# Normalising attention between two block transposes on VectorE, and giving PSUM banks out job by job

## The chip, the cores and the metric

The program runs on one core of one Trainium2 chip, in one launch. The metric is the device time in microseconds (us), the median of several executions. Five engines work side by side and meet through semaphores: TensorE (PE in the profile; PEld is its loading of weights), VectorE (DVE), ScalarE (ACT), GpSimd (POOL) and SyncE (SP), which issues the transfers. TensorE's products go into PSUM, which the kernel lays out as eight banks of 128 partitions by 512 fp32 numbers; VectorE and ScalarE read them from there.

## The reference

One transformer layer: cross-attention of 16 heads of 16 numbers over a context of 120 tokens, then a gated feed-forward part, each behind a layer norm and with a residual. Shapes: x is 16 x 256 x 256, the context 16 x 120 x 256, the hidden width 768.

```python
def attention(query, key, value, ...):            # query = layernorm(x), key = value = ctx
    Q = (query @ Wq.T + bq).reshape(B, Nq, H, D).transpose(0, 2, 1, 3)
    K, V = the same of key and value
    scores = jnp.einsum('bhqd,bhkd->bhqk', Q, K) * SCALE / temperature
    attn = jax.nn.softmax(scores, axis=-1)
    out = jnp.einsum('bhqk,bhkd->bhqd', attn, V).transpose(0, 2, 1, 3).reshape(B, Nq, C)
    return out @ Wo.T + bo

x = x + attention(layernorm(x), ctx, ctx, ...)
h = silu(x' @ wg.T) * (x' @ wu.T)                 # x' = layernorm(x), weights are integers / 127
x = x + h @ wd.T
```

## The kernel before

The 16 batches are worked on one after the other, but in a pipeline: while the feed-forward part of batch n runs, the attention of n + 1 and the projections of n + 2 run beside it. Nothing decides at run time. Each engine runs through a list of numbered steps, and the table SLOTS says in which step which piece of which batch has its place; so each engine has a fixed order, and semaphores alone make it wait. The table comes from a planner that is not part of the kernel.

One batch goes this way. Products of fp32 exactness are made from a high and a low part, so most things exist twice ("hi", made by ScalarE, and "lo", made by VectorE or GpSimd).

- **normT1, q, k, v**: x is normalised, transposed by TensorE (L826) and multiplied with Wq; Wk and Wv are applied to the context. SyncE copies the rows of q and k into the stacked operands qs and ks.
- **A** (eight jobs, L920): scores with the queries on the partitions, into ps_a, of which there are two banks. **max** (L718, VectorE) takes the row maxima from them. **shift** transposes the maxima, and they go into qs as two more rows.
- **B** (eight jobs, L930): scores with the keys on the partitions, maxima already subtracted, into the single bank ps_b. **exp** (L556, ScalarE) writes probs, a ring of six.
- **pv** (two halves of eight heads, L946): v_one is V beside a column block of ones, 32 columns for each head, so a product of a head gives 16 rows of output and 16 rows that all hold the sum of the exponentials. Four heads lie on the 128 partitions, and a half fills ps_o.
- **pv copy** (L562, ScalarE): each half goes from ps_o into pv_T. **attQ** (L847): TensorE transposes pv_T in two times four products, so that queries are on the partitions. **rsum** (L763) takes the reciprocals of the sums, **att** (L769) multiplies, both on VectorE from PSUM. **attT** (four products, L826): TensorE transposes back. **attT hi** (L518) and **attT lo** (L634) split the result, and **wo** (L807) multiplies it with Wo.
- **x1, normT2, gateup** (six jobs, L814), **tanh** (L566), **gate** and **hid** (L775, L779, VectorE), **hid hi** (L549), **hid lo** (L476, GpSimd; the last of six on VectorE, L742), **down** (two jobs, L814), **y** (L666), store.

The jobs other than A, B and pv share four banks ps_w by a fixed table from the kind of job to the bank:

```python
BANKS = {
    ("normT1", 0): 1, ("q", 0): 1, ("k", 0): 3, ("v", 0): 0, ("shift", 0): 2, ("attQ", 0): 3, ("attQ", 1): 1, ("attT", 0): 3, ("wo", 0): 0,
    ...
```

Before a job, TensorE waits until the bank's previous holder has been read out (emptied[...], the table `before`). A also waits for the max two jobs back, and B for the exp of the job before it.

## Time and profile before

| | us |
|---|---|
| median of 3 runs | 395.52 (394.85 to 396.94) |
| the profiled execution | 392.89 |
| its span, first to last instruction of the program | 390.6 |

| engine | busy us in the span | share |
|---|---|---|
| PE | 370.2 | 95% |
| DVE | 297.1 | 76% |
| ACT | 253.7 | 65% |
| POOL | 153.8 | 39% |

Busy time is the union of an engine's instructions. An instruction's time runs from its start to its end, and the next one may start before that end, so the time an instruction takes up in a full queue is read from one start to the next. The profile names lines of the kernel before (L847), and of each instruction what it writes and reads (ps_w<-ident,pv_T). A wait is given with the engine that ended it. The granted clock is the share of full speed that TensorE had in a stretch.

### The profile page before, as it was taken

Reading aid. Unit: us, or ns where it says so; the run is one execution under the profiler, and the core shown is the slowest. Engines: PE = TensorE matmul, PEld = TensorE weight load, DVE = VectorE, ACT = ScalarE, POOL = GpSimd, SP = SyncE. Lnnn points to the kernel's source line nnn. Section 1 sums busy time; section 2 is a strip of 40 time slices with the busy share of each in tenths; the row PEclk is TensorE's granted clock in tenths of the full one; section 3 lists DMA queues with packets and bytes.
Section 4 is the critical chain, followed back from the end, with each engine's and each line's share of the span. In section 5 each row is a group of like instructions: output and inputs, shape, how many; then the busy total and the mean of one; then the engine's idle time right before and its main releaser. Section 6 shows DMA issues by size and latency. Waiting matters only on the chain.

```text
span 390.6 us, 9920 instructions
## 1 busy us (share of the span) xinstructions
PE 370.2 (95%) x3462; PEld 334.0 (86%) x3462; DVE 297.1 (76%) x734; ACT 253.7 (65%) x564; POOL 153.8 (39%) x282
## 2 busy tenths in 40 slices
PE   6779979999999999999999999999999999999985
PEld 6669858889999899889899998989988989887984
DVE  6877659888887788688778878887877788756753
ACT  3551575887786768566668676767767775775441
POOL 3233122362552463444453356326713240614422
PEclk9685999999999999999999999999999999999997
DMA  7899498557556350916839291828451450000000
GB/s 246 269 152 119 97 158 121 80 89 171 58 92 119 60 108 6 134 39 172 140 73 157 63 168 43 137 40 156 106 110 23 75 120 13 31 29 2 27 29 29
DMA packets 61029, 37.70 MB, mean 97 GB/s; under 512 B 33456, under 2 KB 60336, under 8 KB 60976
## 3 DMA queue, kind: packets, MB, share of 16 engines
q1 hardware_dynamic: 60976, 36.99, 52.5%
q8 instruction: 33, 0.54, 0.6%
q14 instruction: 20, 0.16, 0.2%
HBM read 14.04 MB, written 4.19 MB: 47 GB/s over the span
## 4 chain that ended last, share of the span: by engine, by line
PE 79%; DVE 5%; ACT 4%; issue 4%; DMA 3%; POOL 2%; SPq 1%; POOLq 0%; DVEq 0%; ACTq 0%
PE ps_w L814 31%; PE ps_w L807 11%; PE ps_o L946 7%; PE ps_b L930 7%; PE ps_a L920 7%; PE ps_w L799 5%; PE ps_w L826 5%; PE ps_w L847 3%; DMA ks<-k 1%; PE ps_o L898 1%; DMA x_res<-x 1%; DMA probs<-wkT 1%; ACT probs L556 1%; PE ps_w L833 1%; DVE negmax L718 1%
## 5 line engine op out<-in xcount | busy, mean ns | idle before, releaser
L476 POOL TENSOR_TENSOR hidT<-hid,hidT 128x256 fp32r<-128x256 f32 x80 | 58.3, 736 | 128.6 <-ACT hidT L549 128.3
L814 PE MATMUL ps_w<-xn2T,wg 128*128 128x256 f32 x384 | 100.3, 297 | 0.4 <-DVE k_rest L641 0.2
L556 ACT ACTIVATE probs<-ps_b 120x512 f32<-120x512 f32 x128 | 76.0, 593 | 35.0 <-PE ps_b L930 34.7
L814 PE MATMUL ps_w<-xn2T,wu 128*128 128x256 f32 x384 | 93.9, 279 | 0.0
L718 DVE TENSOR_REDUCE negmax<-ps_a 128x4 f32<-128x480 f32 x128 | 80.9, 649 | 10.6 <-PE ps_a L920 10.4
L814 PEld LDWEIGHTS ps_w<-xn2T,wg 128*128 128x128 f32 x384 | 72.2, 188 | 1.8 <-issue 0.5
L814 PEld LDWEIGHTS ps_w<-xn2T,wu 128*128 128x128 f32 x384 | 72.5, 189 | 0.0
L814 PE MATMUL ps_w<-wd,hidT 128*128 128x256 f32 x384 | 55.8, 293 | 3.8 <-POOL hidT L476 2.2
L775 DVE SCALAR_TENSOR_TENSOR hid<-tanh_g,ps_w 128x256 f32<-128x256 f32 x96 | 39.2, 413 | 19.6 <-ACT tanh_g L566 13.6
L814 PEld LDWEIGHTS ps_w<-wd,hidT 128*128 128x128 f32 x384 | 48.9, 192 | 6.0 <-POOL hidT L476 2.8
L930 PE MATMUL ps_b<-qs,ks 98*120 98x256 bf16 x256 | 50.4, 278 | 3.4 <-issue 1.4
L566 ACT ACTIVATE tanh_g<-ps_w 128x256 f32<-128x256 f32 x96 | 35.9, 380 | 25.0 <-PE ps_w L814 23.1
L549 ACT ACTIVATE hidT<-hid 128x256 fp32r<-128x256 f32 x96 | 38.2, 414 | 14.3 <-DVE hid L779 13.8
L920 PE MATMUL ps_a<-ks,qs 96*128 96x120 bf16 x512 | 45.6, 221 | 1.9 <-DMA ks<-k 1.1
L920 PEld LDWEIGHTS ps_a<-ks,qs 96*128 96x128 bf16 x512 | 31.8, 100 | 8.7 <-DVE negmax L718 3.1
L779 DVE TENSOR_TENSOR hid<-hid,ps_w 128x256 f32<-128x256 f32 x96 | 38.1, 414 | 1.2
L930 PEld LDWEIGHTS ps_b<-qs,ks 98*120 98x120 bf16 x256 | 27.3, 133 | 11.0 <-ACT probs L556 5.9
L946 PE MATMUL ps_o<-probs,v_one 120*32 120x256 f32 x512 | 34.3, 385 | 0.1
L807 PE MATMUL ps_w<-xn1T,wq 128*128 128x256 f32 x192 | 28.7, 303 | 3.4 <-issue 2.4
L807 PEld LDWEIGHTS ps_w<-xn1T,wq 128*128 128x128 f32 x192 | 25.8, 206 | 4.6 <-issue 2.9
L481 POOL TENSOR_TENSOR q<-q_rest,q 128x512 bf16<-128x512 f32 x16 | 20.1, 1255 | 22.8 <-ACT q L535 22.8
L807 PE MATMUL ps_w<-wo,attT 128*128 128x256 f32 x192 | 26.1, 285 | 0.0
(95 smaller groups left out, 600.9 us busy)
## 6 DMA issues: line engine op xcount, KB each, us to landing
qs<-q SPq DMA_DIRECT2D x96, 128.0 KB, 4.5
ks<-k SPq DMA_DIRECT2D x96, 60.0 KB, 3.3
x_tok<-x SPq DMA_DIRECT2D x16, 256.0 KB, 4.5
x_res<-x SPq DMA_DIRECT2D x16, 256.0 KB, 4.4
out<-y SPq DMA_DIRECT2D x16, 256.0 KB, 3.7
ctx_raw<-ctx SPq DMA_DIRECT2D x16, 120.0 KB, 4.3
y<-wgT SPq DMA_DIRECT2D x2, 384.0 KB, 5.7
x<-wuT SPq DMA_DIRECT2D x2, 384.0 KB, 6.8
```

Of the source, the lines that this page charges most:

```text
L476: nc.gpsimd.tensor_tensor(hidT[:, 1, f], hid[:, f % 2], hidT[:, 0, f].bitcast(F32), ALU.subtract).then_inc(hid_lo, 1)
L549: nc.scalar.activation(hidT[:, 0, f], hid[:, f % 2], ACT.Copy).then_inc(hi["hid"], 1)
L556: nc.scalar.activation(probs[0:NKV, e % PROBS], ps_b[0:NKV], ACT.Exp).then_inc(exp_done, 1)
L566: nc.scalar.activation(tanh_g[:, f % 2], bank_of("gateup", f)[:, 0:NQ], ACT.Tanh, scale=DEQ / 2).then_inc(tanh_done, 1)
L718: nc.vector.tensor_reduce(negmax[:, n % RING, qt, h0:h0 + AG], ps_a[ga % 2][:, 0:AG * NKV].rearrange("p (h k) -> p h k", h=AG), AX.X, ALU. ...
L775: nc.vector.scalar_tensor_tensor(hid[:, f % 2], tanh_g[:, f % 2], 1.0, ps[:, 0:NQ], ALU.add, ALU.mult).then_inc(gated_done, 1)
L779: nc.vector.tensor_tensor(hid[:, f % 2], hid[:, f % 2], ps[:, NQ:2 * NQ], ALU.mult).then_inc(emptied["gateup"], 1)
L807: last = nc.tensor.matmul(dst, lhsT, rhs, start=(k == 0 and one is sums[0]), stop=(k == len(one) - 1), skip_group_check=True)
L814: last = nc.tensor.matmul(dst, lhsT, rhs, start=(start and k == 0), stop=(stop and k == len(terms) - 1), skip_group_check=True)
L920: last = nc.tensor.matmul(ps_a[ga % 2][:, k * NKV:(k + 1) * NKV], qs[n % RING][0:KS_ROWS, h0 + k, qt * P:(qt + 1) * P], ks[n % RING][0:KS_ ...
L930: last = nc.tensor.matmul(ps_b[0:NKV, k * NQ:(k + 1) * NQ], ks[n % RING][:, gb * HG + k], qs[n % RING][:, gb * HG + k], start=True, stop=True)
L946: last = nc.tensor.matmul(ps_o[k % HQ * VW:(k % HQ + 1) * VW, k // HQ], v_one[n % RING][:, h], probs[0:NKV, count(n, GROUPS, h // HG) % PR ...
```

## The change

- **Normalisation.** The copy of pv out of PSUM, the transposes attQ and attT on TensorE, and pv_T are gone. In their place stand three block transposes on VectorE: two ("turn") read the two halves of pv from PSUM and write `turned`, in which each block of 32 x 32 is transposed, so that 32 queries of a head are on its 32 partitions; rsum is one reciprocal over 32 columns, att is two products from SBUF, and a third transpose ("back") of att gives att_back, in which the rows are again those of the output and the queries run along the columns. attT hi and lo now read att_back in SBUF. The rows of Wo are laid out to suit.
- **pv** is one run of 16 products, eight heads into ps_o and eight into a bank that it is given; it waits for all eight exp of its batch and for the first turn of the batch before.
- **Banks.** ps_a, ps_b and four ps_w have become seven ps_w. A and B are jobs as the others are, and BANKS now gives a digit to each single job of each batch. Each job waits for the last holder of its bank, whatever kind that was.
- **probs** is a ring of twelve.
- SLOTS and START are new throughout, for all engines and for the transfers.

```diff
 BANKS = {
-    ("normT1", 0): 1, ("q", 0): 1, ("k", 0): 3, ("v", 0): 0, ...
+    "normT1": "3166003631515065",
+    "A": "24521502203425065216355203236612653656253616140260446024253032044560366415536053120043121424266513236203002362302356053322121431",
...
-    PROBS = 6
+    PROBS = 12
...
-        ps_a = [psum(f"ps_a{b}", [P, 512]) for b in range(2)]
-        ps_b = psum("ps_b", [P, 512])
         ps_o = psum("ps_o", [P, HALF // HQ, NQ])
-        ps_w = [psum(f"ps_w{b}", [P, 512]) for b in range(4)]
+        ps_w = [psum(f"ps_w{b}", [P, 512]) for b in range(7)]
...
-                for n, half in due("pv copy", i, 2):
-                    at_least(act, full["attQ"], count(n - 1, QT, QT))
-                    act.wait_ge(pv_done, count(n, 2, half + 1))
-                    nc.scalar.activation(pv_T[:, 2 * half:2 * half + 2], ps_o[:], ACT.Copy).then_inc(pv_copied, 1)
...
-                for n, t in due("rsum", i, QT):
-                    o = bank_of("attQ", t)[:].rearrange("p (h v) -> p h v", v=VW)
-                    dve.wait_ge(full["attQ"], count(n, QT, t + 1))
-                    nc.vector.reciprocal(rsum[:, t], o[:, :, D]).then_inc(rsum_done, 1)
+                for n, half in due("turn", i, 2):
+                    at_least(dve, att_done, count(n - 1, 2, 2))
+                    dve.wait_ge(full["pv"], count(n, 1, 1))
+                    got, done = ((ps_o, turned_first), (bank_of("pv", 0, n), emptied["pv"]))[half]
+                    nc.vector.transpose(turned[:, 2 * half:2 * half + 2].rearrange("p g q v -> p (g q v)"),
+                                        got[:] if half else got[:].rearrange("p g q -> p (g q)")).then_inc(done, 1)
+                for n, _ in due("rsum", i):
+                    dve.wait_ge(turned_first, count(n, 1, 1))
+                    dve.wait_ge(emptied["pv"], count(n, 1, 1))
+                    nc.vector.reciprocal(rsum[:], turned[:, :, :, D]).then_inc(rsum_done, 1)
...
+                    for c in range(CC):
+                        nc.vector.tensor_tensor(att[:, c].rearrange("p q (g d) -> p g q d", d=D), turned[:, 2 * c:2 * c + 2, :, 0:D],
+                                                rsum[:, 2 * c:2 * c + 2].unsqueeze(3).to_broadcast([P, 2, QB, D]), ALU.mult).then_inc(att_done, 1)
+                for n, _ in due("back", i):
+                    at_least(dve, emptied["attT"], count(n - 1, 1, 1))
+                    dve.wait_ge(att_done, count(n, 2, 2))
+                    nc.vector.transpose(flat(att_back), att[:].rearrange("p c q v -> p (c q v)")).then_inc(full["attT"], 1)
...
+                elif kind == "pv":
+                    pe.wait_ge(emptied["B"], count(n, GROUPS, GROUPS))
+                    pe.wait_ge(emptied["v"], count(n, 1, 1))
+                    if n == 0:
+                        pe.wait_ge(wide_set, 1)
+                    at_least(pe, turned_first, count(n - 1, 1, 1))
+                    for h in range(H):
+                        dst = ps_o[:, h // HQ] if h < HALF else ps[:, (h - HALF) // HQ * NQ:((h - HALF) // HQ + 1) * NQ]
+                        last = nc.tensor.matmul(dst[h % HQ * VW:(h % HQ + 1) * VW], v_one[n % RING][:, h],
+                                                probs[0:NKV, count(n, GROUPS, h // HG) % PROBS, h % HG * NQ:(h % HG + 1) * NQ], start=True, stop=True)
```

**TensorE's order.** A row is a run of equal instructions: its line, what it writes and reads, the shape it writes, and how many there are. Before, in the stretch where the attention of batch 0 ends and that of batch 1 is under way:

```order
L847 MATMUL ps_w<-ident,pv_T 128x128 x4
L930 MATMUL ps_b<-qs,ks 120x256 x2
L847 MATMUL ps_w<-ident,pv_T 128x128 x4
L920 MATMUL ps_a<-ks,qs 128x120 x8
L930 MATMUL ps_b<-qs,ks 120x256 x2
L912 TENSOR_LOAD wide_int
L826 MATMUL ps_w<-ident,xn 128x128 x4
L930 MATMUL ps_b<-qs,ks 120x256 x2
L826 MATMUL ps_w<-ident,att 128x128 x4
L920 MATMUL ps_a<-ks,qs 128x120 x8
L930 MATMUL ps_b<-qs,ks 120x256 x2
L946 MATMUL ps_o<-probs,v_one 32x256 x8
```

The two attQ (pv_T), attT (att) and, at the end, one half of pv stand between single jobs of A and B. In the changed kernel (L853 is A, L861 is B, L881 is pv, L816 is v, L824 is q, L843 are transposes of xn, L866 is shift), around the pv of batch 1:

```order
L861 MATMUL ps_w<-qs,ks 120x256 x6
L824 MATMUL ps_w<-xn1T,wq 128x256 x12
L866 MATMUL ps_w<-ident,negmax 16x128 x2
L816 MATMUL ps_w<-wv,ctxT 120x256 x6
L853 MATMUL ps_w<-ks,qs 128x120 x8
L881 MATMUL ps_o<-probs,v_one 32x256 x8
L881 MATMUL ps_w<-probs,v_one 32x256 x8
L853 MATMUL ps_w<-ks,qs 128x120 x4
L843 MATMUL ps_w<-ident,xn 128x128 x4
L853 MATMUL ps_w<-ks,qs 128x120 x8
L861 MATMUL ps_w<-qs,ks 120x256 x10
L853 MATMUL ps_w<-ks,qs 128x120 x4
```

The transposes of pv_T and att are gone, pv is one run, and jobs of B stand three and five in a row (two products each).

**VectorE's order**, in the middle of the program, before:

```order
L666 SCALAR_TENSOR_TENSOR y<-ps_w,x 128x256
L763 RECIPROCAL rsum<-ps_w 128x16
L775 SCALAR_TENSOR_TENSOR hid<-tanh_g,ps_w 128x256
L763 RECIPROCAL rsum<-ps_w 128x16
L769 TENSOR_TENSOR att<-ps_w,rsum 128x256 x2
L779 TENSOR_TENSOR hid<-hid,ps_w 128x256
L718 TENSOR_REDUCE negmax<-ps_a 128x4
L775 SCALAR_TENSOR_TENSOR hid<-tanh_g,ps_w 128x256
L779 TENSOR_TENSOR hid<-hid,ps_w 128x256
L634 TENSOR_TENSOR attT<-ps_w,attT 128x512
```

And in the changed kernel, the same work of one batch (L792 is gate, L796 hid, L726 max, L642 a "lo"):

```order
L772 STREAM_TRANSPOSE turned<-ps_o 128x512
L772 STREAM_TRANSPOSE turned<-ps_w 128x512
L674 SCALAR_TENSOR_TENSOR y<-ps_w,x 128x256
L766 TENSOR_TENSOR v_one<-ps_w,smalls 120x16x16
L777 RECIPROCAL rsum<-turned 128x32
L782 TENSOR_TENSOR att<-turned,rsum 128x2x8x16 x2
L642 TENSOR_TENSOR xn2T<-ps_w,xn2T 128x512
L726 TENSOR_REDUCE negmax<-ps_w 128x4 x2
L674 SCALAR_TENSOR_TENSOR y<-ps_w,x 128x256
L787 STREAM_TRANSPOSE att_back<-att 128x512
L792 SCALAR_TENSOR_TENSOR hid<-tanh_g,ps_w 128x256
L796 TENSOR_TENSOR hid<-hid,ps_w 128x256
```

Three transposes of 128 x 512 have come in, one reciprocal has gone, and between the steps that need each other's result other work stands in most places.

## Rows read from the trace of the kernel before

**Rows 1.** Page, part 1: each engine's busy us, share of the span, instructions.

```profile
PE 370.2 (95%) x3462; PEld 334.0 (86%) x3462; DVE 297.1 (76%) x734; ACT 253.7 (65%) x564; POOL 153.8 (39%) x282
```

**Rows 2.** Stretches: length; PE, PEld, DVE, ACT, POOL busy us; clock, DMA share, GB/s.

```profile
0.00:71.32 71.32, 59.25 (x467) 52.61 (x467) 52.20 (x117) 36.50 (x67) 23.17 (x51) 0.86 0.91 162
71.32:355.81 284.49, 282.82 (x2781) 256.04 (x2780) 225.71 (x571) 203.16 (x463) 120.02 (x215) 1.00 0.49 89
355.81:390.60 34.79, 28.09 (x217) 25.36 (x216) 19.22 (x48) 14.03 (x35) 10.65 (x18) 0.92 0.07 24
```

**Rows 3.** Timeline, PE: second half of pv, batches 1 and 15; start us, us.

```profile
71.32 1.07 PE L946 MATMUL ps_o<-probs,v_one 120*32 120x256 f32 x16
...
355.81 1.07 PE L946 MATMUL ps_o<-probs,v_one 120*32 120x256 f32 x16
```

**Rows 4.** Timeline, PE, steady part: attQ, attT and pv, with their neighbours.

```profile
203.79 0.60 PE L847 MATMUL ps_w<-ident,pv_T 128*128 128x128 f32 x4
204.23 0.38 PE L930 MATMUL ps_b<-qs,ks 98*120 98x256 bf16 x2
204.45 0.60 PE L847 MATMUL ps_w<-ident,pv_T 128*128 128x128 f32 x4
204.81 0.37 PE L814 MATMUL ps_w<-xn2T,wg 128*128 128x256 f32 x1
205.01 0.28 PE L814 MATMUL ps_w<-xn2T,wu 128*128 128x256 f32 x1
...
206.28 0.60 PE L826 MATMUL ps_w<-ident,att 128*128 128x128 f32 x4
...
209.36 1.07 PE L946 MATMUL ps_o<-probs,v_one 120*32 120x256 f32 x16
210.36 0.43 PE L930 MATMUL ps_b<-qs,ks 98*120 98x256 bf16 x2
```

**Rows 5.** Groups by shape: count, busy us, mean ns of one, idle before, releaser.

```profile
L562 ACT ACTIVATE pv_T<-ps_o 128x512 f32<-128x512 f32 x32 | 18.9, 592 | 2.3 <-PE ps_o L946 2.2
L769 DVE TENSOR_TENSOR att<-ps_w,rsum 128x256 f32<-128x256 f32 x32 | 11.3, 393 | 0.0
L634 DVE TENSOR_TENSOR attT<-ps_w,attT 128x512 fp32r<-128x512 f32 x16 | 11.0, 689 | 2.3 <-ACT attT L518 1.8
L763 DVE RECIPROCAL rsum<-ps_w 128x16 f32<-128x16 f32 x32 | 8.1, 257 | 10.1 <-PE ps_w L847 9.3
L611 DVE TENSOR_TENSOR wk<-probs,wk 128x512 fp32r<-128x512 f32 x1 | 1.6, 1648 | 0.0
L609 DVE CAST wk<-probs 128x512 fp32r<-128x512 f32 x1 | 0.4, 429 | 0.6 <-DMA probs<-wkT 0.6
L617 DVE RECIPROCAL smalls<-smalls 128x2 f32<-128x2 f32 x1 | 0.1, 102 | 0.0
```

**Rows 6.** Timeline, DVE, steady part: attT lo and the max behind it.

```profile
207.79 0.69 DVE L634 TENSOR_TENSOR attT<-ps_w,attT 128x512 fp32r<-128x512 f32 x1
208.40 0.65 DVE L718 TENSOR_REDUCE negmax<-ps_a 128x4 f32<-128x480 f32 x1
```

**Rows 7.** Waits of DVE, 71.32 to 355.81: us in total, times, longest.

```profile
DVE hid L775 <- ACT tanh_g L566: 9.9, 18, 1.6
DVE rsum L763 <- PE ps_w L847: 8.8, 13, 1.9
...
DVE negmax L718 <- PE ps_a L920: 5.6, 10, 1.2
DVE y L666 <- PE ps_w L814: 5.3, 8, 1.2
```

**Rows 8.** Chain that ended last, in the start: start us, us.

```profile
3.46 4.24 DMA probs<-wkT
...
24.22 4.57 DMA ks<-k
```

**Rows 9.** Timeline, PE, in the end: attQ of the last batch.

```profile
360.82 1.33 PE L847 MATMUL ps_w<-ident,pv_T 128*128 128x128 f32 x8
```

More of the change, by code:

```diff
@@ L26 @@
+    "shift": "2105514445343335",
+    "B": "16251041113015032142066250340421203025655160523552250632413646065353226105560302034426016254132564014662136411535241024134560132",
+    "pv": "4535405631151415",
+    "wo": "6251361211152661",
+    "normT2": "0154621310620204",
+    "gateup": "341534132603340320314050526433504032604634146456503432105641321460120605065630245034465013500152",
+    "down": "43316204404231523423506550524631",
 }
 PIECES = {
-    "A": 8, "B": 8, "pv": 2, "gateup": 6, "down": 2, "attQ": 2, "exp": 8, "pv copy": 2, "tanh": 6, "hid hi": 6, "max": 8, "y": 2,
@@ L31 @@
-    "rsum": 2, "gate": 6, "hid": 6, "hid lo": 5, "k rows": 3, "q rows": 3,
+    "A": 8, "B": 8, "turn": 2, "gateup": 6, "down": 2, "exp": 8, "tanh": 6, "hid hi": 6, "max": 8, "y": 2,
+    "gate": 6, "hid": 6, "hid lo": 5, "k rows": 3, "q rows": 3,
 }
 PAIRED = ("k", "k hi", "k rest", "k mid", "k third", "load ctx", "ctx hi", "ctx lo")
-LENGTH = {"PE": 592, "ACT": 507, "DVE": 613, "POOL": 161, "SP": 179}
-JOB_KINDS = ("k", "normT1", "q", "v", "shift", "attQ", "attT", "wo", "normT2", "gateup", "down")
+LENGTH = {"PE": 528, "ACT": 475, "DVE": 645, "POOL": 161, "SP": 179}
@@ L40 @@
+JOB_KINDS = ("A", "B", "k", "normT1", "q", "v", "shift", "pv", "wo", "normT2", "gateup", "down")
 START = {
-    "warm": "0 1 2 3 4 5 6 8 11 12 35 36 37 40 41 43",
-    "squares": "17 18 21 22 23 27",
-    "sum": "45",
-    "read": "74",
-    "int hi": "3 8 9",
-    "v ones": "0",
-    "ones row": "3 20 54",
+    "warm": "0 1 2 3 4 6 7 8 9 13 14 15 36 38 39 40",
+    "squares": "17 19 20 22 32 34",
+    "sum": "47",
+    "read": "59",
+    "int hi": "2 5 8",
+    "ones row": "0 2 35",
+    "v ones": "1",
@@ L328, in build @@
         gint_hi, gint_lo = sem("gint_hi"), sem("gint_lo")
-        full = {k: sem(f"{k}_full") for k in ("shift", "normT2", "down", "gateup", "normT1", "q", "attQ", "attT", "k", "v", "wo")}
-        a_full, b_full, pv_done = sem("a_full"), sem("b_full"), sem("pv_done")
+        full = {k: sem(f"{k}_full") for k in ("A", "B", "shift", "normT2", "down", "gateup", "normT1", "q", "pv", "attT", "k", "v", "wo")}
         hi = {k: sem(f"{k}_hi") for k in ("shift", "normT2", "normT1", "q", "attT", "k", "ctx", "hid")}
@@ L360, in build @@
         for step in range(LENGTH["PE"]):
+            if step in start("warm"):
+                before["warm", step] = holder.pop(6, None)
             for kind, idx, n, bank in jobs_at(step):
@@ L839, in job @@
                     last = transposes(ps, xn2)
-                elif kind == "attT":
-                    pe.wait_ge(emptied["attQ"], count(n, QT, QT))
-                    last = transposes(ps, att)
-                elif kind == "attQ":
-                    if idx == 0:
-                        pe.wait_ge(pv_copied, count(n, 2, 2))
-                    for k in range(PV):
-                        last = nc.tensor.transpose(ps[:, k * P:(k + 1) * P], pv_T[:, k, idx * P:(idx + 1) * P], ident[:])
+                elif kind == "pv":
[8 more added lines that the diff above has]
+                                                probs[0:NKV, count(n, GROUPS, h // HG) % PROBS, h % HG * NQ:(h % HG + 1) * NQ], start=True, stop=True)
                 elif kind == "q":
@@ L936, in step @@
                     job(kind, idx, n, ps_w[bank])
-                for n, half in due("pv", i, 2):
-                    pe.wait_ge(exp_done, count(n, GROUPS, (half + 1) * GROUPS // 2))
-                    if half == 0:
-                        pe.wait_ge(emptied["v"], count(n, 1, 1))
-                    if half == 0 and n == 0:
-                        pe.wait_ge(wide_set, 1)
-                    at_least(pe, pv_copied, count(n, 2, half))
-                    for k in range(HALF):
-                        h = half * HALF + k
-                        last = nc.tensor.matmul(ps_o[k % HQ * VW:(k % HQ + 1) * VW, k // HQ], v_one[n % RING][:, h],
-                                                probs[0:NKV, count(n, GROUPS, h // HG) % PROBS, h % HG * NQ:(h % HG + 1) * NQ], start=True, stop=True)
-                    last.then_inc(pv_done, 1)
             steps("PE", step)
```

150 lines of the change are left out of this document (74 added, 76 removed), and 173 rows, old and new, of the table SLOTS.

## The prediction, made before the changed kernel ran

> **What bounds the kernel now.** The engines' busy times come first [rows 1]: TensorE is busy for 370.2 of 390.6 us, VectorE for 297.1. A share over the whole span mixes three stages, so the second look is at stretches [rows 2], cut at the second half of pv of batch 1 and of batch 15 [rows 3]. Between the two lie 14 batches in 284.49 us, 20.32 us each. There TensorE is busy for 282.82 us, all but 1.7 us, at the full clock (1.00). The reader is to see that this stage is TensorE's. Busy time alone would not prove it, since products overlap; the starts do [rows 4]: four transposes are followed by the next product 0.36 to 0.44 us later, with no hole between groups. VectorE is busy for 225.71 us of the stage, 16.12 a batch, and idle for 58.8, 4.20 a batch. Start (71.32 us) and end (34.79 us) are full of waits and are looked at apart.
>
> **What the change takes from TensorE.** Of each batch 12 transposes go: two attQ of four and one attT of four [rows 4]. A group of four takes 0.44 us up to the next start (203.79 to 204.23) or 0.36 (204.45 to 204.81), and in the second case the product behind it holds the place for 0.20 us (204.81 to 205.01), a little long for its form; so 0.44 for each group, 1.32 us a batch. pv in one run is worth little: each half takes 1.00 us (209.36 to 210.36), and only one entry into another form of product can be saved. Nothing to 0.1 us; I take 0.08, what the change of form cost just above. Together 1.40 us a batch, and **if TensorE stays the bound** a batch takes 18.92.
>
> **What it gives to VectorE.** Three transposes of 128 x 512 a batch, an operation that the trace of before does not have. The nearest rows of the same size [rows 5]: attT lo, 512 columns from PSUM, 0.689 us; the plain cast of 512 columns in SBUF, 0.429; the dearest operation on 512 columns, wk in the start, 1.648. I take 0.69, since two of the three read PSUM as attT lo does, and keep 0.43 and 1.65 for the range. In a full queue such an operation takes up less than its duration: attT lo starts at 207.79 and the max behind it at 208.40, 0.61 us for 0.69 [rows 6]. Three times 0.61 is 1.83. The reciprocals: two of 16 columns at 0.257 go, one of 32 comes. From 2 columns (0.102) to 16 (0.257) a column costs 0.011 us, so 32 columns take some 0.43; less than the 0.51 that go, but it waits for both turns to end, so I count nothing gained. att stays two products of 256 columns, from SBUF in place of PSUM, 0.393 before; I put 0.05 a batch on its new strides. Sum: 1.88 us a batch, **18.00 in place of 16.12**.
>
> The Trainium skill has a price for such a transpose (VectorE: DVE Perf Modes, "The three transpose paths"): 311 ns for 128 x 128 in bf16; carried on to 512 columns at that page's 0.96 GHz and one column a cycle, an estimate by that page, this is 0.71 us, and the sum would be 1.94 in place of 1.88. No run here shows it yet.
>
> **The other engines.** ScalarE loses two copies a batch at 0.592 us [rows 5]; it was busy for 203.16 of 284.49 us in the steady stage, so this is worth nothing by itself. Its exp no longer waits for half of pv (the ring of twelve). GpSimd does what it did. The larger ring and Wo's layout cost nothing in the loop.
>
> **What now waits for what.** At 18.92 us a batch VectorE would have 0.92 us of idle time left where it had 4.20. Of those 4.20 us, 19.7 us in 14 batches, or 1.41 each, ended with TensorE (rsum, max and y [rows 7]); these shrink when VectorE is the later of the two, and the wait for attQ has no place any more. The other 2.79 are mostly round trips over ScalarE and GpSimd, such as gate waiting for tanh [rows 7]. VectorE runs in a fixed order, so a wait at its head holds up everything behind it: max, gate, hid and the "lo" parts, which empty the banks. TensorE's next job then waits for its bank, with all later products queued behind it. With a bank for each job this coupling is wider: 31.5 jobs a batch share seven banks, so a bank comes round after 7/31.5 of a batch, some 4.3 us, where ps_a came round in 5.1 (two banks, eight jobs) and ps_w in 4.7 (four banks, 17.5 jobs); only B gains, from 2.5. pv also waits for the exp of all eight B, and everything on TensorE stands behind it.
>
> How much of the 2.79 stays is the number that I can't read. None of it can stay beyond 0.92 if TensorE is to be full; all of it would make 20.79 a batch. A wait for a round trip vanishes where VectorE has other work queued in front of it, and now it has 1.88 us more of that in each batch. I take half, 1.40: **19.40 us a batch**, 0.92 less than before, 12.9 us over 14 batches.
>
> **Start and end.** In the end the last batch's 12 transposes still stand in TensorE's row (eight of them at 360.82 [rows 9]), and of the chain behind pv the copy and two transposes on TensorE go and three transposes on VectorE come: 0.59 + 0.88 + 0.44 against 3 x 0.69 is about even for the chain, 1.3 us less for TensorE, which is busy in 28.09 of 34.79 us there [rows 2]. I take 1.3. In the start SyncE's row is new: wv goes ahead of the second x and the third x behind the weights, so that wk has as many transfers of 256 KB in front of it as before, and the chain over wk and the rows of k [rows 8] keeps its length; wo goes ahead of the integer weights. Zero, with 2 us to either side.
>
> **The forecast.** 12.9 + 1.3 = 14.2 us off the profiled execution's 392.89 (2.3 of it around the span) gives 378.7. That execution was 2.6 us under the median of the runs, so the median comes to **381.3 us**.
>
> **Rivals.**
>
> *TensorE stays full.* The waits fit into 0.92 us; then 1.40 x 14 + 1.3 = 20.9 us go, 374.6. For it: before, TensorE lost 1.7 us in 284. Against it: VectorE would be at 95% in a fixed order, and it was at 79%. The low price of a transpose, 0.43 us, leads here too (17.2 us of work a batch).
>
> *The waits stay.* VectorE's round trips don't shrink: 18.00 + 2.79 = 20.79 a batch, 0.47 more than before, which gives 395.5 + 6.6 - 1.3 = 401; with 2.3 of them left there is no change. For it: the chain turn, rsum, att, back, attT lo is all on one engine now and has ScalarE in the middle, and banks come round faster. Against it: a third of the idle time had TensorE as its cause.
>
> *The transpose is dear, and the kernel slower.* One mechanism, in the steady stage: at 1.65 us each [rows 5] three take 4.71 us of VectorE's row, 20.88 a batch, with 1.40 of waits 22.28; 1.96 x 14 = 27.4 us more and 1.3 less, 421.6. It decides from 1.00 us for a transpose: 16.12 + 0.05 + 3 x 0.92 + 1.40 = 20.32. For it: no row shows fp32 through this path. Against it: the only 512 columns above 0.70 are one instruction in the start.
>
> *The transposes don't overlap with their neighbours.* Three times 0.69, 2.07 in place of 1.83, 19.64 us a batch: 9.5 + 1.3 off, 384.7. In the rows all neighbours overlap by some 0.08 us [rows 6], but a transpose may have to gather its block first.
> The Trainium skill says so of every VectorE operation (VectorE: DVE Perf Modes, "The DRAIN you can't avoid"): the next one starts when the pipe has run empty. By that rule attT lo and max would not overlap as they do here [rows 6]; the trace disagrees for those, and the same page lets an operation that is not held start earlier.
>
> **Chances.** Forecast 0.46, TensorE full 0.20, no overlap 0.05, waits stay 0.18 (0.02 of it still faster, 0.10 no change, 0.06 slower), dear transpose 0.11. About 0.5% is what a measurement of this kernel can tell from no change, 393.5 to 397.5. So faster 0.73, same 0.10, slower 0.17. The range runs from TensorE full with a start 2 us better, 372, to just above no change, 398; below it I leave 0.04, above it the dear transpose and the worst of the waits, 0.15.
>
> **What would show it.** Right: 19 to 20 us from one pv to the next between batches 1 and 15; VectorE busy for some 18 us of each; a transpose of 0.65 to 0.75 us with the next start 0.08 earlier; TensorE with holes of some 0.5 us a batch that end with VectorE. TensorE without holes there speaks for the first rival; VectorE idle for over 2 us a batch with ScalarE as the releaser for the second; transposes of 1 us and more for the third. Wrong in another way: a start or an end that differs by more than 3 us, or holes on TensorE that end with ScalarE's exp at pv.

## The result, and the profile after

The changed kernel takes **378.36 us** (377.89 to 378.56) against 395.19 (394.32 to 396.94) for the kernel before on the same chip: ratio 0.9567, 95% interval 0.9532 to 0.9602. Forecast were 381.3 us, in a range of 372 to 398. Its profiled execution took 378.51 us, with a span of 376.0.

Stretches of the profile after, cut where pv of batch 1 and of batch 15 begins (length; busy us and count of PE, PEld, DVE, ACT, POOL; clock, DMA share, GB/s):

```profile
0.00:71.02 71.02, 55.54 (x435) 50.82 (x435) 54.86 (x118) 34.22 (x64) 25.27 (x51) 0.86 0.93 171
71.02:341.79 270.77, 264.14 (x2619) 240.43 (x2617) 251.31 (x595) 187.40 (x435) 123.47 (x212) 1.00 0.48 91
341.79:376.00 34.21, 26.57 (x221) 24.25 (x220) 21.05 (x54) 13.84 (x35) 10.90 (x20) 0.92 0.07 25
```

Set these beside [rows 2]. The 14 batches of the middle take 19.34 us each in place of 20.32: 13.7 us, which is nearly all of the gain; start and end give 0.3 and 0.6. How the gain falls on the three stages depends on the cut, though: before, pv comes in two halves, and the first half of batches 1 and 15 starts at 62.98 and 352.19; cut there, the middle of before is 289.21 us, 20.66 a batch, and the start is shorter by 8. TensorE is busy for 18.87 us a batch and has holes (time without a product) of 0.47 (0.12 before). VectorE is busy for 17.95 (16.12 before) and idle for 1.39 (4.20 before). So the work of one engine grew by more than that of the other shrank, and time is gained all the same because two thirds of VectorE's idle time went.

What VectorE's new work costs, groups by shape of the profile after (columns as in [rows 5]):

```profile
L782 DVE TENSOR_TENSOR att<-turned,rsum 128x256 f32<-128x256 f32 x32 | 17.2, 579 | 0.5
L642 DVE TENSOR_TENSOR attT<-att_back,attT 128x512 fp32r<-128x512 f32 x16 | 11.8, 740 | 1.6 <-ACT attT L530 1.6
L772 DVE STREAM_TRANSPOSE turned<-ps_o 128x512 f32<-128x512 f32 x16 | 11.3, 707 | 0.3 <-PE ps_w L881 0.3
L787 DVE STREAM_TRANSPOSE att_back<-att 128x512 f32<-128x512 f32 x16 | 11.3, 703 | 0.4
...
L772 DVE STREAM_TRANSPOSE turned<-ps_w 128x512 f32<-128x512 f32 x16 | 10.8, 677 | 0.0
...
L777 DVE RECIPROCAL rsum<-turned 128x32 f32<-128x32 f32 x16 | 5.5, 344 | 0.4
```

A transpose takes 0.68 to 0.71 us, as attT lo did in [rows 5]. att is the surprise: 579 ns in place of 393 for the same 256 columns. Timeline of VectorE behind the pv of batch 7 (start us, us):

```profile
193.46 0.70 DVE L772 STREAM_TRANSPOSE turned<-ps_o 128x512 f32<-128x512 f32 x1
194.09 0.67 DVE L772 STREAM_TRANSPOSE turned<-ps_w 128x512 f32<-128x512 f32 x1
194.69 0.38 DVE L674 SCALAR_TENSOR_TENSOR y<-ps_w,x 128x256 f32<-128x256 f32 x1
195.57 0.43 DVE L766 TENSOR_TENSOR v_one<-ps_w,smalls 120x256 f32<-120x256 f32 x1 [0.50 <-PE ps_w L816]
195.91 0.34 DVE L777 RECIPROCAL rsum<-turned 128x32 f32<-128x32 f32 x1
196.35 0.76 DVE L782 TENSOR_TENSOR att<-turned,rsum 128x256 f32<-128x256 f32 x2
197.03 0.68 DVE L642 TENSOR_TENSOR xn2T<-ps_w,xn2T 128x512 fp32r<-128x512 f32 x1
197.63 1.21 DVE L726 TENSOR_REDUCE negmax<-ps_w 128x4 f32<-128x480 f32 x2
198.76 0.41 DVE L674 SCALAR_TENSOR_TENSOR y<-ps_w,x 128x256 f32<-128x256 f32 x1
199.09 0.70 DVE L787 STREAM_TRANSPOSE att_back<-att 128x512 f32<-128x512 f32 x1
```

Two things are to be seen. A transpose of 0.70 us takes up 0.63 (193.46 to 194.09). And the new operations don't stand in one piece: y, v out, xn2T lo, two max and another y, on which TensorE's banks or its next jobs wait, stand between them.

### The profile page after: what moved, and what is told of

Read it like the earlier page. It is cut to its first block, busy times and chain, and to the rows that moved or that the text cites. A ratio compares the mean times of both kernels' runs of the same rounds, so it can differ in the third digit from the quotient of the medians.

```text
span 376.0 us, 9527 instructions
## 1 busy us (share of the span) xinstructions
PE 346.3 (92%) x3270; PEld 315.5 (84%) x3270; DVE 327.2 (87%) x766; ACT 235.5 (63%) x532; POOL 159.6 (42%) x282
## 4 chain that ended last, share of the span: by engine, by line
PE 50%; DVE 27%; issue 8%; ACT 6%; SPq 3%; DMA 3%; POOL 0%; DVEq 0%; ACTq 0%
PE ps_w L831 19%; PE ps_w L824 11%; PE ps_w L861 6%; DVE negmax L726 5%; PE ps_w L853 4%; PE ps_o L881 3%; PE ps_w L816 3%; SPq L424 2%; DVE hid L792 2%; PE ps_w L881 2%; DVE hid L796 2%; DMA qs<-shiftT 2%; DVE att L782 2%; PE ps_w L843 2%; DVE stats L655 2%
## 5 line engine op out<-in xcount | busy, mean ns | idle before, releaser
L488 POOL TENSOR_TENSOR hidT<-hid,hidT 128x256 fp32r<-128x256 f32 x80 | 59.7, 753 | 103.1 <-ACT hidT L561 102.4
L831 PE MATMUL ps_w<-xn2T,wg 128*128 128x256 f32 x384 | 98.7, 295 | 1.8 <-DVE xn2T L642 1.6
L726 DVE TENSOR_REDUCE negmax<-ps_w 128x4 f32<-128x480 f32 x128 | 78.7, 645 | 5.0 <-PE ps_w L853 4.7
L568 ACT ACTIVATE probs<-ps_w 120x512 f32<-120x512 f32 x128 | 71.1, 600 | 17.9 <-PE ps_w L861 17.7
L831 PE MATMUL ps_w<-wd,hidT 128*128 128x256 f32 x384 | 51.9, 288 | 2.7 <-DVE turned L772 1.5
L792 DVE SCALAR_TENSOR_TENSOR hid<-tanh_g,ps_w 128x256 f32<-128x256 f32 x96 | 38.8, 413 | 10.0 <-ACT tanh_g L574 7.4
L853 PE MATMUL ps_w<-ks,qs 96*128 96x120 bf16 x512 | 43.2, 221 | 3.7 <-DVE q_rest L649 1.8
L861 PE MATMUL ps_w<-qs,ks 98*120 98x256 bf16 x256 | 41.7, 280 | 4.9 <-DMA qs<-shiftT 3.3
L853 PEld LDWEIGHTS ps_w<-ks,qs 96*128 96x128 bf16 x512 | 32.0, 100 | 9.9 <-DVE negmax L726 2.9
L796 DVE TENSOR_TENSOR hid<-hid,ps_w 128x256 f32<-128x256 f32 x96 | 38.3, 413 | 1.3
L861 PEld LDWEIGHTS ps_w<-qs,ks 98*120 98x120 bf16 x256 | 28.8, 135 | 8.2 <-issue 3.5
L493 POOL TENSOR_TENSOR q<-q_rest,q 128x512 bf16<-128x512 f32 x16 | 19.3, 1208 | 36.4 <-ACT q L547 36.4
L824 PE MATMUL ps_w<-xn1T,wq 128*128 128x256 f32 x192 | 28.9, 304 | 4.3 <-DVE xn1T L642 4.2
L824 PEld LDWEIGHTS ps_w<-xn1T,wq 128*128 128x128 f32 x192 | 25.9, 205 | 5.6 <-issue 3.4
L824 PE MATMUL ps_w<-wo,attT 128*128 128x256 f32 x192 | 26.7, 289 | 2.1 <-DVE attT L642 1.8
L478 POOL TENSOR_TENSOR vareps<-meanvar,eps_col 128x2 f32<-128x2 f32 x32 | 8.7, 272 | 43.3 <-DVE meanvar L662 43.3
```

What stands on the lines that cost most here:

```text
L488: nc.gpsimd.tensor_tensor(hidT[:, 1, f], hid[:, f % 2], hidT[:, 0, f].bitcast(F32), ALU.subtract).then_inc(hid_lo, 1)
L493: nc.gpsimd.tensor_tensor(t[:, 2], rest[:], t[:, 1], ALU.subtract).then_inc(lowest[kind], 1)
L568: nc.scalar.activation(probs[0:NKV, e % PROBS], bank_of("B", gb, n)[0:NKV], ACT.Exp).then_inc(emptied["B"], 1)
L726: nc.vector.tensor_reduce(negmax[:, n % RING, qt, h0:h0 + AG], bank_of("A", ga, n)[:, 0:AG * NKV].rearrange("p (h k) -> p h k", h=AG), AX. ...
L792: nc.vector.scalar_tensor_tensor(hid[:, f % 2], tanh_g[:, f % 2], 1.0, ps[:, 0:NQ], ALU.add, ALU.mult).then_inc(gated_done, 1)
L796: nc.vector.tensor_tensor(hid[:, f % 2], hid[:, f % 2], ps[:, NQ:2 * NQ], ALU.mult).then_inc(emptied["gateup"], 1)
```

## Which engine sets the pace

Three runs change the work of one engine by a known amount. The first gives TensorE its transposes back:

```diff
                 elif kind == "q":
                     pe.wait_ge(emptied["normT1"], count(n, 1, 1))
+                    idle(ps)
...
+            def idle(ps):
+                for k in range(4):
+                    nc.tensor.transpose(ps[:, k * P:(k + 1) * P], ident[:], ident[:])
```

The call stands at the head of normT2 and wo too.

> The changed kernel with TensorE's twelve transposes put back as idle work: four of the identity at the head of the jobs q, normT2 and wo, each into the job's own bank, after its waits and before its products. VectorE's work is that of the changed kernel. TensorE is busy for 18.87 of 19.34 us a batch in the stage between the pv of batch 1 and of batch 15; twelve transposes at 0.11 us are 1.32 us more. Theory (the transposes taken from TensorE are what pays; both engines are nearly full): 20.2 us of work a batch and some 0.2 to 0.5 of holes, 20.4 to 20.7 a batch, 15 to 19 us more plus 1 in the end: 394 to 398 us, back where the kernel before stands. Rival (VectorE sets the pace and TensorE's holes give way): TensorE can only be filled up, 20.2 a batch, 12 us more: about 390. Second rival (the transposes were cheaper than I counted): under 388.

It took 393.6 us (392.59 to 395.15), ratio to the kernel before on the same chip 0.998 (0.995 to 1.002); all ratios below are taken in this way. The second leaves the third transpose out:

```diff
-                    nc.vector.transpose(flat(att_back), att[:].rearrange("p c q v -> p (c q v)")).then_inc(full["attT"], 1)
```

> The changed kernel without the third block transpose: att goes to attT hi and lo as it is, so attention's output is in the wrong places (that part of the computation is left out). VectorE has one transpose, 0.60 to 0.63 us a batch, less to do, and the chain behind pv is shorter by one step. Theory (both engines are nearly full, TensorE has 0.47 us of holes a batch and VectorE is the one that makes them): 0.2 to 0.47 us a batch less, 3 to 6.5 us over 14 batches, and up to 0.7 in the end: 371.5 to 375.5 us. Rival (TensorE alone is the bound): 377.5 to 378.4. Rival (VectorE alone is the bound): all of 0.63 a batch, 9 us: 369.

It took 374.59 us, ratio 0.948 (0.942 to 0.955). The third adds one:

```diff
+                    if half:
+                        nc.vector.transpose(spare[:], got[:])
                     nc.vector.transpose(turned[:, 2 * half:2 * half + 2].rearrange("p g q v -> p (g q v)"),
```

> The changed kernel with a fourth block transpose on VectorE: the half of pv in the given bank is transposed once more, into a tile that nobody reads, ahead of its own turn. 0.60 us of work a batch more on VectorE, which is idle for 1.39 us of 19.34. Theory (VectorE's remaining waits are round trips that its queue doesn't hide, so what is added is paid for in part): 0.3 to 0.6 us a batch, 4 to 9 us: 382.5 to 387.5 us. Rival (TensorE is the bound and VectorE's idle time takes it up): 378.4 to 380.

It took 382.68 us, ratio 0.970 (0.963 to 0.978). The middle stretches of the three, in this order, cut like the one above:

```profile
72.87:356.29 283.42, 278.89 (x2775) 256.50 (x2773) 252.95 (x595) 187.45 (x435) 123.16 (x212) 1.00 0.45 87
```

```profile
72.28:340.46 268.18, 263.40 (x2618) 240.62 (x2616) 243.78 (x581) 187.64 (x435) 122.77 (x212) 1.00 0.48 91
```

```profile
70.69:346.61 275.92, 267.11 (x2618) 241.24 (x2616) 259.51 (x609) 187.90 (x435) 123.66 (x212) 1.00 0.46 89
```

Busy time and length divided by 14: twelve transposes on TensorE are 1.05 us of its busy time and cost 0.90 us of time. 0.54 us less on VectorE gives 0.18; 0.59 us more costs 0.37. So TensorE sets the pace, and VectorE has the larger part in TensorE's holes: 0.34 us a batch with one transpose less, 0.47 as changed, 0.63 with one more. These figures come from one profiled execution each; by the medians the second run gains 3.8 us and the third loses 4.3, and the interval of the second overlaps that of the changed kernel (0.953 to 0.960). What ended TensorE's waits in the middle of the changed kernel (us in total, times, longest), the longest two rows:

```profile
PE ps_w L824 <- DVE attT L642: 1.5, 3, 0.7
PE ps_w L861 <- DMA qs<-shiftT: 1.5, 2, 1.0
```

Of the 6.1 us in all such rows 4.2 ended with VectorE, and 1.5 with a transfer. With its transposes back TensorE has 0.32 of holes and VectorE 2.18 of idle time, and the gain is gone. My theory held in the second and the third run; the first came out between theory (394) and rival (390), just under the theory's range, because holes closed in part.

## The move alone, in the old order

The kernel before with the new normalisation, everything else in its place; VectorE transposes ScalarE's copy pv_T in the steps of rsum, and multiplies and transposes back in the step of att:

```diff
                 for n, t in due("rsum", i, QT):
...
-                    nc.vector.reciprocal(rsum[:, t], o[:, :, D]).then_inc(rsum_done, 1)
+                    nc.vector.transpose(turned[:, 2 * t:2 * t + 2].rearrange("p g q v -> p (g q v)"),
+                                        pv_T[:, 2 * t:2 * t + 2].rearrange("p g q -> p (g q)")).then_inc(turned_done, 1)
+                    if t == 1:
+                        dve.wait_ge(turned_done, count(n, 2, 2))
+                        nc.vector.reciprocal(rsum[:], turned[:, :, :, D]).then_inc(rsum_done, 1)
...
-                elif kind == "attT":
...
-                elif kind == "attQ":
```

> The kernel before with the new normalisation alone: its order on every engine, its fixed banks, its ring of six probs and pv in two halves with ScalarE's copy into pv_T stay; TensorE's transposes attQ and attT are gone, and VectorE transposes pv_T twice, multiplies and transposes back, in the steps in which rsum and att stood. TensorE has 1.32 us a batch less to do (18.9), VectorE 1.9 to 2.3 more (18.0 to 18.4). Theory (the move of the work is what pays, but the old order was laid out for TensorE as the bound, so some of VectorE's round trips stay): 19.6 to 20.1 us a batch, 382 to 390 us. Rival (order and banks are not needed for the gain): 378 to 381. Rival (without the new order the waits of VectorE take the gain): 392 to 402.

It took **430.41 us**, ratio 1.083 (1.071 to 1.096): outside everything that I had written down. Then the same with banks given job by job, and the order still the old one:

```diff
-        def bank_of(kind, idx):
-            return ps_w[BANKS[kind, idx]]
+        def bank_of(kind, idx, n):
+            return ps_w[bank_number(kind, idx, n)]
...
-                    at_least(pe, exp_done, count(n, GROUPS, gb))
+                    held("B", gb, n)
```

> The kernel before with the new normalisation, as in the run of it alone (430.4 us), and now its banks given job by job too: A, B and the other jobs share seven banks, and each job takes the one that was free the longest in that run's trace. The order on all engines stays that of the kernel before. In the run of the normalisation alone TensorE stood still for 33 us between the pv of batch 1 and 15, 18.0 of it in B waiting for the exp that empties the one bank of B, 8.7 in gateup waiting for hid, 4.1 in A waiting for max; and its granted clock was 0.96 there. Theory (the old order puts VectorE's three transposes where others wait, and banks only choose who waits): 415 to 432 us. Rival (the single bank of B and the fixed banks turn VectorE's lateness into TensorE's holes; without them the work moved pays off): 380 to 400. Between 400 and 415 both have a share.

423.66 us, ratio 1.075 (1.068 to 1.081), in the range of the theory that banks only choose who waits. Banks alone give back 7 of the 52 us that lie between 430 and the changed kernel, and even these are not clear of noise, since the two intervals overlap. Middle stretches of the two (from the second half of pv of batch 1 to that of batch 15), the normalisation alone first:

```profile
76.61:391.22 314.61, 281.35 (x2613) 246.84 (x2612) 259.27 (x599) 202.67 (x463) 122.87 (x215) 0.96 0.44 80
```

```profile
74.97:381.51 306.54, 276.48 (x2613) 243.30 (x2612) 258.10 (x599) 200.94 (x462) 122.23 (x213) 0.97 0.45 83
```

VectorE works 18.52 us a batch, and its idle time stayed: 3.95, where it was 4.20 [rows 2]. 18.52 + 3.95 = 22.47 us, and there is the rival "the waits stay", with all of VectorE's idle time and not only the 2.79 that I had counted. TensorE has holes of 2.38 us a batch; it is busy for 20.10, hardly less than before (20.20), although twelve transposes went. The granted clock says why: 0.96, not 1.00. (In the trace that leaves the third transpose out, below, the clock is at 0.97, and nearly the same number of products takes 0.29 us a batch less.) One hole, from the trace of the normalisation alone, first VectorE (start us, us):

```profile
194.59 0.42 DVE L783 SCALAR_TENSOR_TENSOR hid<-tanh_g,ps_w 128x256 f32<-128x256 f32 x1
194.93 0.70 DVE L765 STREAM_TRANSPOSE turned<-pv_T 128x512 f32<-128x512 f32 x1
195.67 0.35 DVE L769 RECIPROCAL rsum<-turned 128x32 f32<-128x32 f32 x1
196.13 1.20 DVE L774 TENSOR_TENSOR att<-turned,rsum 128x256 f32<-128x256 f32 x2
197.43 0.71 DVE L778 STREAM_TRANSPOSE att_back<-att 128x512 f32<-128x512 f32 x1
198.07 0.38 DVE L787 TENSOR_TENSOR hid<-hid,ps_w 128x256 f32<-128x256 f32 x1
```

then TensorE:

```profile
196.33 0.28 PE L822 MATMUL ps_w<-xn2T,wu 128*128 128x256 f32 x1
196.45 0.39 PE L920 MATMUL ps_a<-ks,qs 96*128 96x120 bf16 x4
199.50 0.43 PE L930 MATMUL ps_b<-qs,ks 98*120 98x256 bf16 x2 [2.66 <-ACT probs L558]
...
200.62 0.41 PE L822 MATMUL ps_w<-xn2T,wu 128*128 128x256 f32 x1
```

and the stretches around the next such hole (222.10 to 224.80):

```profile
215.00:220.00 5.00, 5.00 (x48) 4.89 (x45) 3.74 (x11) 2.20 (x5) 1.50 (x5) 1.00 0.51 123
220.00:225.00 5.00, 2.31 (x24) 2.06 (x23) 4.72 (x10) 2.20 (x6) 1.83 (x2) 0.89 1.09 137
225.00:230.00 5.00, 5.00 (x33) 3.46 (x33) 3.52 (x8) 2.91 (x8) 1.52 (x3) 0.50 0.91 169
```

Between a gate (194.59) and its hid (198.07) VectorE runs through the last turn, rsum, att and the third transpose. ScalarE's hid hi waits for that hid, behind it in ScalarE's row stands the exp that empties the bank of B, and TensorE stands still for 2.66 us. Some us behind the hole run at a lower granted clock: a product there takes 0.41 us where it took 0.28, and in the 5 us behind the second hole the clock is at 0.50, the lower of its two levels (1.2 of 2.4 GHz). Such a hole is paid for twice. Not every hole is: in this trace the five of 2.7 to 3.5 us between batches 1 and 15 were each followed by 5 us at a mean clock of 0.50 to 0.66, and of the eight of 1.4 to 1.8 us one was (0.66), while seven were followed by 1.00.

Is it that one place? Seven hid were moved ahead of these operations, right behind their gate; nothing else changed:

```diff
-    "hid": "89 92 ... 128 134 ... 273 276 ... 311 314 ... 348 351 ... 386 389 ... 423 426 ...",
+    "hid": "83 92 ... 123 134 ... 270 276 ... 308 314 ... 345 351 ... 383 389 ... 420 426 ...",
```

> The kernel before with the new normalisation alone (430.4 us), with one edit in VectorE's order: in seven batches (1, 2, 6 to 10) a hid stood behind the last turn, rsum, att and the third transpose, while its gate stood ahead of them; there hid now comes right behind its gate. Work and all other places are the same. In the trace of the kernel with the normalisation alone TensorE has one hole a batch that begins while att runs; in batches 6 to 10 it is 2.7 to 3.5 us long, ends with the exp that empties B's bank, and ScalarE's hid hi, which stands ahead of that exp, waits for that very hid (2.8 us in batch 6). After each of these holes the granted clock is at 0.50 to 0.74 for some us. Theory (the place of the new operations in VectorE's row makes the holes, and the holes lower the clock): of the five long holes, 15 us, most go, and with them the lower clock behind them: 405 to 416 us. Rival (VectorE is late by its load; what isn't held by hid is held by max or the next gate): 424 to 431.

434.39 us, ratio 1.103 (1.099 to 1.108). My theory fell: its runs lie from 428.48 to 436.09, those without the edit from 424.87 to 431.26, so nothing was gained, and the median is above the rival's range too. Waits of TensorE from 76 to 392 us (us in total, times, longest), then two without the edit, from 76.6 to 391.2:

```profile
PE ps_a L918 <- DVE negmax L718: 12.1, 9, 3.0
PE ps_b L928 <- ACT probs L556: 8.8, 5, 4.0
PE ps_w L820 <- DVE hid L785: 6.5, 5, 1.8
PE ps_o L944 <- ACT probs L556: 5.3, 4, 1.3
```

```profile
PE ps_b L930 <- ACT probs L558: 18.0, 8, 3.5
PE ps_a L920 <- DVE negmax L720: 4.1, 5, 1.8
```

The edit halved ScalarE's wait for hid (16.3 us in place of 32.4), but the hole went on to whatever stood behind the same operations: A waits for max, and ScalarE's attT hi for the third transpose (20.7 us in place of 6.6), with exp behind it. TensorE's holes stayed at 35 us in all (33 without the edit). Two runs with more and with less work in this order, by the edits of the first and the second run above:

> The kernel before with the new normalisation alone (430.4 us), and TensorE's twelve transposes back as idle work, four at the head of q, normT2 and wo, as in the first experiment. There they cost 1.04 us of busy time and 0.90 us of time a batch; here TensorE has holes of 2.4 us a batch, and its granted clock was 0.96. Theory (VectorE's fixed order sets the pace in the old order, TensorE has time to spare): up to 6 us more, 428 to 437. Rival (TensorE, made slow by its lower clock, sets the pace): all of the work at that clock, 17 us more or above: 445 to 452. If the clock rises to 0.98 or above because TensorE rests less, the time may fall below 428.

444.55 us, ratio 1.123 (1.116 to 1.130): in the middle 0.96 us a batch for 1.02 of busy time that TensorE's twelve transposes add, between theory and rival, nearer the rival.

> The kernel before with the new normalisation alone (430.4 us), less its third transpose: att goes to attT hi and lo as it is, so attention's output is in the wrong places (that part of the computation is left out). In the new order the same edit took 0.54 us a batch from VectorE's work and 0.18 from the time between pv and pv. Theory (in the old order VectorE's idle time of 3.95 us a batch is waits that stay whatever it has to do, so its work counts in full): 0.54 to 0.7 us a batch, 8 to 11 us: 419 to 423. Rival (TensorE's holes and clock count, as in the new order): 2 to 5 us, 425 to 429. If the holes close and the clock comes back to 1.00 the gain is larger than VectorE's work: below 415.

411.38 us, ratio 1.048 (1.042 to 1.054), below both ranges, where I had put the case that the holes close. The middle stretches of the two:

```profile
80.23:408.21 327.98, 295.65 (x2765) 263.54 (x2764) 260.45 (x598) 204.12 (x463) 122.45 (x214) 0.95 0.42 77
```

```profile
73.39:374.86 301.47, 277.25 (x2614) 243.52 (x2613) 249.92 (x585) 202.38 (x463) 123.03 (x215) 0.97 0.46 84
```

In the second 0.67 us less on VectorE gives 0.94 us a batch: 0.65 because the holes shrink from 2.38 to 1.73, and 0.29 because TensorE takes less time for its products, with the clock at 0.97. Start and end give 3 us each besides. So in the old order work counts nearly in full on TensorE, and on VectorE more than in full, since holes cost clock; in the new order VectorE's counts for a third to two thirds. Between 423.66 and 378.36 us lie the new order of all engines, and with it what it brings along: pv in one run, the ring of twelve, and no copy of pv. TensorE's longest waits in the middle of the run at 423.66 us:

```profile
PE ps_w L837 <- DVE hid L802: 9.4, 5, 2.3
PE ps_w L830 <- DVE attT L651: 8.1, 6, 3.3
```

Of its 30 us of holes 24 ended with VectorE and 5 with exp; in the rows of waits no exp waited for pv to give up its place in the ring of six, and no operation of VectorE waited for ScalarE's copy. That speaks for the order as the main part, against the ring and the copy, but no run separates them, and which places of the order do it stays open. The new order with banks fixed by kind was not tried, nor the new order with the old normalisation.

## Why att takes long, and a shorter time than that of both kernels

In the changed kernel att reads `turned` and `rsum`, both in SBUF; before, one of its inputs was in PSUM. The long ones stand beside GpSimd; timeline of VectorE and GpSimd after, from 237.5 us:

```profile
237.72 1.16 POOL L493 TENSOR_TENSOR q<-q_rest,q 128x512 bf16<-128x512 f32 x1 [4.12 <-ACT q L547]
238.05 1.89 DVE L782 TENSOR_TENSOR att<-turned,rsum 128x256 f32<-128x256 f32 x2
238.84 1.60 POOL L512 TENSOR_TENSOR x_res<-x_res,smalls 128x256 f32<-128x256 f32 x2
```

The two att take 1.89 us where they took 0.76 at 196.35. The first lasts until GpSimd's operation on q (L493) has ended (238.88) and 0.28 us longer; so does each of the ten long ones, beside this operation or one on x_res or ctxT. attT lo, which also reads two tiles in SBUF, shows the same with 512 columns: the five long ones of sixteen last until GpSimd's operation has ended and 0.55 us longer, twice as much for twice the columns. Where VectorE was first, it was not held: an attT lo from 263.03 took 0.69 us, and GpSimd's hid lo that began at 263.38 took 0.94 where the mean is 0.75. The test moves rsum alone, into PSUM:

```diff
-        rsum = sb("rsum", [P, H // HQ, QB])
+        rsum = ps_o[:, 0, 0:H // HQ * QB].rearrange("p (g q) -> p g q", q=QB)
...
-                    at_least(pe, turned_first, count(n - 1, 1, 1))
+                    at_least(pe, att_done, count(n - 1, 2, 2))
```

> The changed kernel with one tile moved: rsum is written into ps_o, in PSUM, so that att reads one input from SBUF and one from PSUM; pv waits for att of the batch before in place of its first turn. In the changed kernel att has two SBUF inputs and takes 0.42 us at the median but 0.58 at the mean and up to 1.45, and the long ones are those beside which an operation of GpSimd runs: each is as long as that operation still runs, and 0.28 us. Theory (VectorE is held while GpSimd's operation on SBUF runs, if both of VectorE's inputs lie in SBUF): all att at 0.40 to 0.45 us, 0.3 us a batch less on VectorE, of which a third to a half shows in the time: 1.5 to 2.5 us less, 376 to 377. Rival (the long ones come from something else, as the strides of the operands): att stays at 0.58 and the time at 378.

374.8 us (374.47 to 376.25), ratio 0.950 (0.944 to 0.955). att, all instructions of the changed kernel and then of this one (ns min/median/max, first and last start):

```profile
L782 DVE TENSOR_TENSOR att<-turned,rsum x32: 406/420/1451, 54.5 to 346.2; 128x256 f32<-128x256 f32 x32
```

```profile
L782 DVE TENSOR_TENSOR att<-turned,ps_o x32: 402/414/422, 55.2 to 343.9; 128x256 f32<-128x256 f32 x32
```

No att is over 0.422 us any more, also where GpSimd's operation on q runs beside it from end to end. The theory of what holds att is shown. What it is worth in time is less sure: the medians differ by 3.6 us, more than the 1.5 to 2.5 that I gave it, and no run of one kernel reaches those of the other (376.25 at most, 377.89 at least), but the two ratios' intervals overlap; between batches 1 and 15 the traces differ by 2.1 us. The Trainium skill has the rule (SBUF — State Buffer, "Who interferes with whom"): a VectorE instruction with two SBUF inputs contends with a GpSimd instruction that reads SBUF, and one with at most one SBUF input, outside VectorE's 2-port modes, doesn't. The traces agree in both halves. The third transpose into PSUM as well:

```diff
-        att_back = sb("att_back", [P, CC, NQ])
+        att_back = ps_o
```

> The kernel with rsum in PSUM (374.8 us), and the third transpose writes into ps_o too, over rsum, so that attT lo has one input in PSUM and one in SBUF; pv waits for attT lo of the batch before. Of the sixteen attT lo the longest took 1.16 us beside GpSimd, the median 0.685. Theory (one input in PSUM frees VectorE of GpSimd): all attT lo at 0.68 to 0.70 us, under 0.1 us a batch: 0 to 1 us less, 373.8 to 374.8. Rival (a transpose or ScalarE's attT hi is slower on PSUM, or pv comes to wait for attT lo): 375 or more.

**374.11 us** (372.12 to 376.7), ratio 0.949 (0.945 to 0.953): the lowest of all, and in the theory's range. attT lo takes 672 to 693 ns, none more. It can't be told from the run before it; its interval ends just below where that of the changed kernel begins.

The other way to relieve VectorE, attT lo on GpSimd, alone and with rsum in PSUM:

```diff
+                for n, _ in due("attT lo pool", i):
+                    nc.gpsimd.tensor_tensor(attT[:, 1]..., att_back[:]..., attT[:, 0]..., ALU.subtract).then_inc(emptied["attT"], 1)
```

> The changed kernel with attT lo on GpSimd in place of VectorE, each in the place of GpSimd's list where attT hi was done in the trace of the changed kernel; it reads att_back and attT, both in SBUF. VectorE has 0.74 us a batch less to do, GpSimd, which is busy for 8.8 of 19.34 us, some 1.2 to 1.4 us more, by its 0.75 us for 256 columns. Leaving out a transpose (0.54 us a batch less work on VectorE) gave 3.8 us. Theory (the gain is that of work taken from VectorE): 3 to 5 us less, 373.5 to 375.5. Rival (GpSimd's step is twice as long and holds VectorE's operations with two SBUF inputs, and wo waits for it): no gain, 378 to 381.

> The last two edits together: rsum in PSUM and attT lo on GpSimd. VectorE has about 1.0 us a batch less to do; TensorE's 18.87 us a batch of work can't be undercut, and it had 0.47 us of holes. Theory (TensorE becomes the bound once VectorE has a us to spare): 19.0 us a batch at the best, 4 to 6 us less than the changed kernel: 372.5 to 374.5. Rival (GpSimd's longer step takes back what VectorE gains): 376 to 379.

378.17 us, ratio 0.958 (0.953 to 0.964), and 374.96, ratio 0.950 (0.945 to 0.954): it is worth nothing either time, and the second is not below rsum in PSUM alone, between its theory and its rival. Waits of VectorE in the middle of the first of the two:

```profile
DVE hid L797 <- ACT tanh_g L579: 7.9, 15, 1.9
...
DVE hid L797 <- POOL hidT L489: 4.6, 9, 1.4
```

VectorE has 0.61 us a batch less to do and 0.67 more idle time (2.06). attT lo takes 1.285 us on GpSimd, the hid lo behind it come late, and gate waits for them: 4.6 us in place of 1.0. That is 3.6 of the 9.4 us that the idle time grew by; gate's waits for tanh grew by as much (7.9 in place of 4.5) and max's for TensorE by 2.5, which I did not follow up. For the first of the two the rival was right.

## The prediction, point by point

- **What bounds the kernel, and what goes from TensorE.** Right. 18.92 us a batch were forecast for a full TensorE, and its work is 18.87. Its busy time fell by 1.33 (20.20 to 18.87), where 1.40 was forecast (the 18.92 took it off the whole 20.32, holes included); pv in one run takes 1.87 us (190.76 to 192.63), where 1.92 was forecast.
- **What VectorE gets.** 18.00 against 17.95, by errors that cancel, which is luck. The transposes were right: 0.63 taken up, 0.61 forecast, with 0.07 us of overlap. The Trainium skill (VectorE: DVE Perf Modes, "The DRAIN you can't avoid") has the next operation wait until VectorE's pipe is empty, and lets one that is not held start earlier; the trace shows the second. att was the term that failed: 0.05 us a batch for "strides" where it was 0.37, and the cause was two inputs in SBUF beside GpSimd. With rsum in PSUM att takes 0.41 us in place of 0.393, 0.04 a batch for two, so the strides by themselves were priced well. On the other side 0.17 us came from one reciprocal of 0.344 in place of two of 0.257, and the rest from more operations standing close behind each other, which I infer from busy time and did not test.
- **The waits.** 1.40 us of idle time forecast, 1.39 measured. The number was a halving without a row behind it, and that it came true to 0.01 is luck. The forecast let the waits that end with TensorE go whole and kept half of the others; in the changed kernel 6.3 us of the middle (0.45 a batch) still end with TensorE, and 10.2 (0.73) with the other engines, the rest having no row. The holes on TensorE are where I put them, 0.47 for some 0.5, and most of them end with VectorE. That the waits shrink needs more than the move: in the old order 3.95 stayed. I gave the reason (other work queued in front of a wait) and not its condition, that the order must put that work there.
- **Time.** 19.40 us a batch against 19.34, start 0 against 0.3, end 1.3 against 0.6; since the cut alone can move these by more, only their sum is a test. 378.7 was forecast for a profiled execution, and 378.51 came. The 2.6 us that I added to reach the median, because the profiled execution of before lay under all its timed runs, were the largest error: after, the two agree to 0.2 us.
- **Rivals.** "TensorE stays full" was ruled out by 0.47 us of holes, "no overlap" and "dear transpose" by the rows of L772. "The waits stay" is what happens to the same move in the old order, and there its price, 401, was far too low. A batch took 22.47 us, not 20.79: nearly all of VectorE's idle time stayed (3.95, not 2.79), its work was 18.52, not 18.00, and start and end grew by 5 and 2 us. The lower clock is not in that sum either.

## What to carry to other kernels

Work moved from a full engine to one with idle time need not pay by itself: the same move cost 8% in the old order, and gained 4% with a new order of all engines, new banks, a larger ring and pv in one run. When an engine's row gets a run of new operations, look at everything that stands behind them: moving one waiter (hid) ahead of the run gained nothing, because the next ones were held in its place. In the changed kernel other work stands between the new operations; that this is what pays is my reading and not shown by a run of its own. Where a VectorE operation reads two tiles in SBUF while GpSimd works there, put one of them into PSUM.

## What the hardware showed that I had not expected

- VectorE is held until GpSimd's operation ends, and 0.28 us longer for 256 columns (0.55 for 512), if it starts while that operation runs and both its inputs lie in SBUF: 0.42 us became up to 1.45; with one input in PSUM att never took over 0.43.
- In the trace of the normalisation alone each hole of 2.7 to 3.5 us on TensorE is followed by some us at the lower clock (mean of 5 us: 0.50 to 0.66), and seven of eight holes of 1.4 to 1.8 us are not; with holes up to 1.0 us, as in the changed kernel, the clock of the middle stretch stays at 1.00.
- A block transpose of 128 x 512 fp32 takes VectorE 0.68 and 0.71 us from PSUM, 0.70 from SBUF, and 0.72 from SBUF into PSUM, about as long as a subtraction of the same size.
